# Zero-padded mixing matmuls, a longer warm-up and filler matmuls in the first stage of a decoder layer

**Profiler page.** How to read it: one execution, slowest core, us unless ns; L and a number is a source line. 1 busy time by engine, 2 the same in 40 slices (tenths; PEclk the granted TensorE clock), 3 DMA queues, 4 the chain that set the end, 5 groups by cost and what they waited for, 6 DMA issues and landing times.

```text
span 74.4 us, 1293 instructions; the slowest of 8 cores (69.4 to 74.4 us)
## 1 busy us (share of the span) xinstructions
PE 66.8 (90%) x384; PEld 50.6 (68%) x384; DVE 47.5 (64%) x178; ACT 35.3 (47%) x105; POOL 27.6 (37%) x56
## 2 busy tenths in 40 slices
PE   4951999999999999999999689869999999999960
PEld 2311866326556967959765289449999999999940
DVE  0056850243615996882997974845999999576970
ACT  6000368806242677165346778012964294856300
POOL 4650300000004765872699985581000003347000
PEclk9999555555555559999999999999999999999999
DMA  0997999999920000000000000000000000000002
GB/s 4 213 175 261 279 316 286 335 347 327 352 117 0 0 0 4 0 9 9 0 0 0 0 0 0 0 0 9 0 0 0 0 0 4 9 0 0 0 0 71
DMA packets 2231, 5.81 MB, mean 78 GB/s; under 512 B 272, under 2 KB 912, under 8 KB 2224
## 3 DMA queue, kind: packets, MB, share of 16 engines
q1 hardware_dynamic: 2192, 5.73, 25.5%
q0 software_dynamic: 32, 0.00, 0.0%
HBM read 5.60 MB, written 0.13 MB: 77 GB/s over the span
## 4 chain that ended last, share of the span: by engine, by line
PE 77%; DVE 9%; DMA 6%; POOL 2%; issue 1%; SPq 1%; DVEq 0%
PE ps L1144 11%; PE ps L978 8%; PE ps L942 7%; DMA xnat<-in_x 6%; PE ps L1134 5%; PE ps L1133 5%; PE ps L1132 5%; PE ps L1102 3%; PE ps L1084 3%; PE ps L930 2%; DVE nmax L693 2%; DVE xn L541 2%; PE ps L931 2%; PE ps L960 2%; PE ps L958 2%; POOL rstd L325 2%
## 5 line engine op out<-in xcount | busy, mean ns | idle before, releaser
L355 POOL TENSOR_TENSOR wl<-wffn,wh 128x256 fp32r<-128x256 f32 x15 | 10.5, 728 | 1.2 <-ACT wh L428 1.2
L1144 PE MATMUL ps<-wffn,aa 128*128 128x128 f32 x72 | 10.5, 276 | 0.0
L1132 PE MATMUL ps<-xfh,wh 128*128 128x256 f32 x30 | 9.6, 319 | 0.0
L1144 PEld LDWEIGHTS ps<-wffn,aa 128*128 128x128 f32 x72 | 9.3, 192 | 0.2 <-DVE aa L855 0.2
L504 ACT ACTIVATE sg<-ps 128x256 f32<-128x256 f32 x16 | 5.9, 384 | 7.1 <-PE ps L1134 7.0
L1134 PE MATMUL ps<-xfh,wl 128*128 128x256 f32 x30 | 8.5, 285 | 0.0
L1133 PE MATMUL ps<-xfl,wh 128*128 128x256 f32 x30 | 8.5, 282 | 0.0
L855 DVE TENSOR_TENSOR aa<-sg,ps 128x256 f32<-128x256 f32 (+1 forms) x17 | 6.7, 399 | 1.4 <-PE ps L1144 0.7
L341 POOL TENSOR_TENSOR tot<-tot 128x128 f32<-128x128 f32 (+5 forms) x6 | 1.8, 296 | 14.5 <-DVE kq L606 14.5
L908 PE MATMUL ps<-junk 128*128 128x512 bf16 x19 | 6.2, 478 | 0.9 <-DVE junk L544 0.9
L871 DVE SCALAR_TENSOR_TENSOR xtok<-ps,r_tw,xtok 128x128 f32<-128x128 f32 x20 | 6.0, 344 | 0.8 <-PE ps L1144 0.8
(11 more groups left out here) (191 smaller groups left out, 134.1 us busy)
## 6 DMA issues: line engine op xcount, KB each, us to landing
wffn<-in_wffn SPq DMA_DIRECT2D x6, 576.0 KB, 11.7
proj<-in_proj SPq DMA_DIRECT2D x1, 497.0 KB, 6.6
post<-in_post SPq DMA_DIRECT2D x1, 416.0 KB, 7.5
early<-in_early SPq DMA_DIRECT2D x1, 279.0 KB, 4.6
ctxT<-in_ctxT SPq DMA_DIRECT2D x1, 256.0 KB, 7.9
xmix<-in_x_mix SPq DMA_DIRECT2D x1, 192.0 KB, 2.8
ints<-in_ints SPq DMA_DIRECT2D x1, 162.0 KB, 6.8
xnat<-in_x SPq DMA_DIRECT2D x1, 128.0 KB, 4.6
```

The costliest lines, as they stand in the source:

```text
L355: g.tensor_tensor(wl[:, e - WHOLE], wffn[:, e, 0:2 * C], wh[:, e - WHOLE].bitcast(F32), ALU.subtract).then_inc(wl_done, 1)
L1132: t.matmul(dst, hi, xfh[:], start=True, stop=False)
L1144: last = t.matmul(y_at(e, h), aa[:, e % DEPTH, tile(h)], wffn[:, e, 2 * C:3 * C], start=e <= E, stop=e != E)
```

**Timings so far.**

- time, median of 3 runs (lowest to highest): 76.58 us (75.97 to 76.63)
- span of the profiled execution, slowest core (core 7): 74.4 us
- time of the profiled execution itself: not recorded apart from the three runs
- spans of the 8 cores: 72.7, 73.5, 74.1, 74.2, 73.7, 73.9, 69.4, 74.4 us
- mean granted TensorE clock, core 6 and core 7: 0.926 and 0.862
- TensorE busy with matmuls, core 7: 66.8 us, 90% of the span
- VectorE, ScalarE, GpSimd busy, core 7: 47.5, 35.3, 27.6 us

**Computes.**

```python
x_last = jnp.concatenate([jnp.zeros_like(x[:, :1]), x[:, :-1]], axis=1)
b_a = x_last - x
xx = x + b_a * miu_x
h = jnp.tanh(xx @ A).reshape(5, B * T, 32)                 # A: 128 x 160
miu = jnp.einsum('smk,skc->smc', h, Bp).reshape(5, B, T, C) + lam   # Bp: 5 x 32 x 128
x5 = x[None] + b_a[None] * miu
w = td_miu + jnp.tanh(x5[0] @ tdA) @ tdB                   # tdA: 128 x 64, tdB: 64 x 128
k = x5[1] @ Wk.T * jnp.exp(jnp.minimum(w, 0.0))
v = x5[2] @ Wv.T
r = x5[3] @ Wr.T
g = jnp.tanh(x5[4] @ Wg1) @ Wg2                            # Wg1: 128 x 160, Wg2: 160 x 128
y = wkv6(r, k, v, w, u)                                    # the recurrence
```

**Change tried.**

- The matmuls of the mixing stage whose weights had 32 or 64 rows or columns are widened to 128 by 128: `bp`, `hT`, `w1`, `g1b`, `tdA`, `tdB` and `Wg2b` are zero-padded, and the last 32 columns of A and of Wg1 are read as the last 128.
- `bp` and `hT` are cleared on GpSimd, `rp` and `at` now on VectorE; the load of `bp` is issued by ScalarE's queue, after its clearing.
- The warm-up has 16 matmuls of 512 columns in place of 10, and nine calls of `warm` put 18 matmuls of 256 columns into the mixing stage.
- VectorE normalises the three mixing tiles before it waits for x; ScalarE's tanh for w comes ahead of its third group of mixing tanh, and the centring of `wq` comes after the decay, r and k; `miu` of g comes after the products for r and k.

```diff
@@ -63,7 +63,7 @@
 EARLY, NEARLY = _offsets((("ident", P), ("shift", NS * SRC), ("A", NS * LR), ("cols", 10)))
-PROJ, NPROJ = _offsets((("tdA", TDR), ("tdB", C), ("WkT", C), ("WrT", C), ("WvT", C), ("Wg1", GR), ("Wg2a", C), ("Wg2b", C),
+PROJ, NPROJ = _offsets((("tdA", C), ("tdB", C), ("WkT", C), ("WrT", C), ("WvT", C), ("Wg1", GR), ("Wg2a", C), ("Wg2b", C),
                         ("hsel", NH)))
@@ -110,7 +110,7 @@
         xnat = sb("xnat", [P, NK, C])
-        bp = sb("bp", [LR, NS, C])
+        bp = sb("bp", [P, NS, C])
         proj = sb("proj", [P, NPROJ])
@@ -129,7 +129,7 @@
         xx = sb("xx", [C, NS * SRC])
-        hT = sb("hT", [LR, NS, SRC * NS])
+        hT = sb("hT", [P, NS, SRC * NS])
         xT = sb("xT", [C, S + 1])
@@ -139,9 +139,9 @@
         wqc = sb("wqc", [C, C])
-        w1 = sb("w1", [TDR, S])
+        w1 = sb("w1", [P, S])
         g1a = sb("g1a", [P, S])
-        g1b = sb("g1b", [LR, S])
+        g1b = sb("g1b", [P, S])
         gg = sb("gg", [C, S])
@@ -207,7 +207,7 @@
         d_w = [sem(f"d_w{k}") for k in range(EX // WCH)]
-        init_p, mask_done = sem("init_p"), sem("mask_done")
+        init_p, init_v, mask_done = sem("init_p"), sem("init_v"), sem("mask_done")
         ln_st, ln_mv, ln_ve, ln_xn = sem("ln_st"), sem("ln_mv"), sem("ln_ve"), sem("ln_xn")
@@ -296,7 +296,6 @@
             sp.dma_start(xnat[:], x_v).then_inc(d_x, 16)
-            sp.dma_start(bp[:], bp_d).then_inc(d_bp, 16)
             sp.dma_start(proj[:], proj_d).then_inc(d_proj, 16)
@@ -315,8 +314,8 @@
             g.memset(xT[:, 0:1], 0.0).then_inc(init_p, 1)
-            g.memset(rp[:], 0.0).then_inc(init_p, 1)
-            g.memset(at[:], 0.0).then_inc(init_p, 1)
+            g.memset(bp[:], 0.0).then_inc(init_p, 1)
+            g.memset(hT[:], 0.0).then_inc(init_p, 1)
@@ -379,6 +378,10 @@
             act.preload_act_table(ACT.Exp)
+
+            act.wait_ge(init_p, 3)
+            act.dma_start(bp[0:LR], bp_d).then_inc(d_bp, 16)
+            act.wait_ge(init_p, 4)
             for k in range(MT):
@@ -390,31 +393,30 @@
                 for i in range(NS):
-                    src = bank[HB[q]][i * LR:(i + 1) * LR, 0:n] if i < P // LR else bank[HB[q]][0:LR, S:S + n]
-                    last = a.activation(hT[:, s0:s1, :].rearrange("m s (t i) -> m (s t) i", i=NS)[:, :, i], src, ACT.Tanh)
+                    src = bank[HB[q]][i * LR:(i + 1) * LR, 0:n] if i < P // LR else bank[HB[q]][P - LR:P, S:S + n]
+                    last = a.activation(hT[0:LR, s0:s1, :].rearrange("m s (t i) -> m (s t) i", i=NS)[:, :, i], src, ACT.Tanh)
                 last.then_inc(h_done, 1)
...
             tanh_of(1)
+            act.wait_ge(w1_pe, 1)
+            a.activation(w1[:], bank[3][:, 0:S], ACT.Tanh).then_inc(w1_done, 1)
             tanh_of(2)
-            act.wait_ge(w1_pe, 1)
-            a.activation(w1[:], bank[3][0:TDR, 0:S], ACT.Tanh).then_inc(w1_done, 1)
-
+            act.wait_ge(w2_pe, 1)
+            a.activation(dec[:], bank[3][:, S:2 * S], ACT.Exp, bias=col["td_miu"]).then_inc(dec_done, 1)
+
+            act.wait_ge(r_pe, 1)
+            act.wait_ge(init_v, 2)
+            for n in range(NH):
+                a.activation(rp[head(n), :, n, :], bank[4][head(n), 0:S].rearrange("p (k t) -> p k t", k=NK), ACT.Copy).then_inc(r_done, 1)
+            act.wait_ge(k_done, 1)
+            a.activation(kq0[:], kq[:], ACT.Copy).then_inc(kq0_done, 1)
             act.wait_ge(d_post, 16)
...
             a.activation(wqc[:], W["wq"], ACT.Identity, bias=wq_mean[:, 1:2]).then_inc(wq_step, 1)
-            act.wait_ge(w2_pe, 1)
-            a.activation(dec[:], bank[3][:, S:2 * S], ACT.Exp, bias=col["td_miu"]).then_inc(dec_done, 1)
-
-            act.wait_ge(r_pe, 1)
-            act.wait_ge(init_p, 4)
-            for n in range(NH):
-                a.activation(rp[head(n), :, n, :], bank[4][head(n), 0:S].rearrange("p (k t) -> p k t", k=NK), ACT.Copy).then_inc(r_done, 1)
-            act.wait_ge(k_done, 1)
-            a.activation(kq0[:], kq[:], ACT.Copy).then_inc(kq0_done, 1)
             act.wait_ge(mq_pe, 1)
@@ -430,7 +432,7 @@
             a.activation(g1a[:], bank[7][:, 0:S], ACT.Tanh)
-            a.activation(g1b[:], bank[7][0:LR, S:2 * S], ACT.Tanh).then_inc(g1_done, 1)
+            a.activation(g1b[:], bank[7][:, S:2 * S], ACT.Tanh).then_inc(g1_done, 1)
             high(9, 10)
@@ -542,6 +544,8 @@
             v.memset(junk[:], 0.0).then_inc(junk_done, 1)
+            v.memset(rp[:], 0.0).then_inc(init_v, 1)
+            v.memset(at[:], 0.0).then_inc(init_v, 1)
             own = lambda t: xnat[:, t, :]
@@ -554,14 +558,10 @@
             with_eps(LN_MIX + 1, MT - 1)
+            normed(0, LN_MIX, 1, mix)
+            normed(1, LN_MIX + 1, MT - 1, lambda t: mix(1 + t))
             dve.wait_ge(d_x, 16)
-            for t in range(NK):
-                row_stats(LN_OWN + t, own(t))
-            normed(0, LN_MIX, 1, mix)
-            for t in range(NK):
-                mean_variance(LN_OWN + t)
-            with_eps(LN_OWN, NK)
-            normed(1, LN_MIX + 1, MT - 1, lambda t: mix(1 + t))
+            moments(LN_OWN, NK, own)
@@ -580,7 +580,7 @@
             dve.wait_ge(own_done, 1)
-            dve.wait_ge(init_p, 4)
+            dve.wait_ge(init_p, 2)
             v.tensor_tensor(dx[:], xT[:, 0:S], xT[:, 1:], ALU.subtract).then_inc(dx_done, 1)
@@ -908,7 +908,7 @@
             pe.wait_ge(junk_done, 1)
-            warm(10, 7)
+            warm(16, 7)
@@ -921,6 +921,7 @@
                 t.matmul(bank[3 + k][:, 0:len(slots) * SRC], xn[:, LN_MIX + k, :], shift[:, c], start=True, stop=True).then_inc(mix_pe, 1)
+                warm(2, 7, S)
@@ -928,7 +929,7 @@
                 t.matmul(b[:, 0:n], A[:, 0:P], xx[:, s0 * SRC:s1 * SRC], start=True, stop=True)
-                t.matmul(b[0:LR, S:S + n], A[:, P:GR], xx[:, s0 * SRC:s1 * SRC], start=True, stop=True).then_inc(h_pe, 1)
+                t.matmul(b[:, S:S + n], A[:, GR - P:GR], xx[:, s0 * SRC:s1 * SRC], start=True, stop=True).then_inc(h_pe, 1)
@@ -942,24 +943,29 @@
             pe.wait_ge(d_bp, 16)
+            warm(4, 0, S)
             pe.wait_ge(h_done, 1)
...
             pe.wait_ge(d_proj, 16)
-            t.matmul(bank[3][0:TDR, 0:S], W["tdA"], xT[:, 1:], start=True, stop=False)
+            t.matmul(bank[3][:, 0:S], W["tdA"], xT[:, 1:], start=True, stop=False)
+            warm(2, 1, S)
+            pe.wait_ge(mixed_done, W_ + 1)
+            t.matmul(bank[3][:, 0:S], W["tdA"], mixed[:, W_], start=False, stop=True).then_inc(w1_pe, 1)
+            warm(2, 1, S)
             pe.wait_ge(h_done, 2)
             miu(R_)
-            pe.wait_ge(mixed_done, W_ + 1)
-            t.matmul(bank[3][0:TDR, 0:S], W["tdA"], mixed[:, W_], start=False, stop=True).then_inc(w1_pe, 1)
             miu(K_)
-            pe.wait_ge(h_done, 3)
-            miu(G_)
+            warm(2, 6, S)
             pe.wait_ge(w1_done, 1)
-            t.matmul(bank[3][:, S:2 * S], W["tdB"][0:TDR], w1[:], start=True, stop=True).then_inc(w2_pe, 1)
+            t.matmul(bank[3][:, S:2 * S], W["tdB"], w1[:], start=True, stop=True).then_inc(w2_pe, 1)
+            warm(2, 6, S)
             pe.wait_ge(x5_dve, 1)
...
             t.matmul(bank[6][:, 0:S], W["WkT"], x5[:, K_], start=True, stop=True).then_inc(k_pe, 1)
+            pe.wait_ge(h_done, 3)
+            miu(G_)
             miu(V_)
@@ -990,7 +996,7 @@
             level(2)
-            t.matmul(bank[7][0:LR, S:2 * S], W["Wg1"][:, P:GR], x5[:, G_], start=True, stop=True).then_inc(g1_pe, 1)
+            t.matmul(bank[7][:, S:2 * S], W["Wg1"][:, GR - P:GR], x5[:, G_], start=True, stop=True).then_inc(g1_pe, 1)
             level(3)
@@ -1010,7 +1016,7 @@
             t.matmul(bank[7][:, 0:S], W["Wg2a"], g1a[:], start=True, stop=False)
-            t.matmul(bank[7][:, 0:S], W["Wg2b"][0:LR], g1b[:], start=False, stop=True).then_inc(g_pe, 1)
+            t.matmul(bank[7][:, 0:S], W["Wg2b"], g1b[:], start=False, stop=True).then_inc(g_pe, 1)
@@ -1193,7 +1199,7 @@
             "tdA": g("L0_attn_tdA"), "tdB": g("L0_attn_tdB"), "WkT": g("L0_attn_Wk").T, "WrT": g("L0_attn_Wr").T,
-            "WvT": g("L0_attn_Wv").T, "Wg1": g("L0_attn_Wg1"), "Wg2a": g("L0_attn_Wg2")[:P], "Wg2b": g("L0_attn_Wg2")[P:],
+            "WvT": g("L0_attn_Wv").T, "Wg1": g("L0_attn_Wg1"), "Wg2a": g("L0_attn_Wg2")[:P], "Wg2b": np.concatenate([np.zeros((P - LR, C), np.float32), g("L0_attn_Wg2")[P:]]),
             "hsel": np.repeat(np.eye(NH, dtype=np.float32), HD, axis=0)}),
```

**After the run.** Faster: a run takes 7.7% less time than it did.

The kernel after takes 70.72 us (median of 4 runs, 70.11 to 71.70) against 76.60 us (75.97 to 76.69) for the kernel before on the same chip: a ratio of 0.923, 95% interval 0.915 to 0.932. In the profiled execution (70.35 us) the slowest core is core 0 with a span of 68.6 us, where core 7 had 74.4 us before. Medians and ranges here are of all runs; intervals leave disturbed runs out.

What follows compares the result with a forecast made beforehand. The prediction took TensorE at half its clock as the bound. Gains of 1.2 us (start), 6.4 us (stretch) and 1 us (first levels), less 2.5 us given back, summed as 76.58 - 8.6 + 2.5 = 70.5 us, range 68.0 to 75.5 us.

Steps and rivals of the forecast that it cites:

- What bounds it: TensorE at half clock between 7 and 28 us: On core 7, first mixing transpose at 7.15 us to first level product at 23.07 us, first levels at half clock until 28 us.
- The 9.5 us: Stretch from first mixing transpose to first level product: 15.9 us becomes about 9.5 us if full clock holds, -6.4 us.
- The load of x leaves the head of the chain, start near 5.9 us, 1.2 us won: Head of the chain: without the load of x, first transpose starts near 5.9 us, behind the longer warm-up, -1.2 us.
- Zero rows and columns add no work, as a matmul is paid by its moving columns: Padded matmuls: zero rows and columns add no work to the path, since moving columns set a matmul's cost.
- Padding and fillers together make the activity dense, which holds the clock: Mixing stage: zero rows and columns and the fillers make TensorE's activity dense; -6.4 us if the full clock holds.
- The first levels gain 1 us: First levels of the recurrence, at half clock until 28 us before, gain perhaps 1 us.
- 2.5 us given back to ScalarE's tanh, VectorE's mixing, fillers and late falls of the clock: About 2.5 us against the gain: tanh and mixing bound the stretch, fillers delay products, the slowest core may lose its clock.
- The rival: the clock falls in spite of the fillers, 78.9 us: Mixing stage: clock falls, 18 fillers cost 3.5 us against 1.2 us won, about 78.9 us; slower had chance 0.10.

**Why the forecast of 70.5 us held, and where its steps failed.**

The measured 70.72 us lies 0.2 us from the forecast and well inside its range. The main cause of the gain is the zero-padding of the mixing matmuls to the full array: added alone to the kernel before (with the clearing and the load that go with it) it gave 70.28 us against 76.02 us, as much as the whole change. It works in two ways, and the first is the larger:

- The clock. With narrow products the cores that lost the full clock at 7 to 9 us had it back only at 25 to 28.5 us; with padded ones at 10.8 to 15.4 us.
- The spacing of the products. A padded coefficient product is followed by the next product sooner, by 0.19 us at full clock and about 0.26 us at half, as the next weight load starts beside the running product instead of with the next one. On a core whose clock fell at 8.6 us this was worth 1.3 us up to the third coefficient product, and 3.3 us followed with the return of the clock. Where the clock held in any case, with a warm-up of 16 and the old orders, the stretch from the first transpose to the first level product took 9.6 us with narrow products and 9.2 us with padded ones: 0.45 us.

The longer warm-up is the second part of weight: alone it gave 72.41 us. With the padding it gave 68.98 us, which is better than the whole change; with the new orders of work added to these two the kernel took 70.25 us.

Point by point:

- **What bounds it: TensorE at half clock between 7 and 28 us.** Right. The products of the stage take 0.59 us after where they took 1.22 us, and the distance from the first transpose to the first level product fell from 15.9 to 12.3 us on the slowest core; the forecast had 9.5 us plus an allowance of 2.5. The 9.5 us themselves, worked out from the one core that lost its clock late, were sound: the kernel before with the warm-up of 16 took 9.6 us on the three cores that kept the clock.
- **The load of x leaves the head of the chain, start near 5.9 us, 1.2 us won.** Failed. The start came at 6.44 us on the slowest core, 0.7 us earlier: 16 warm-up matmuls themselves keep TensorE until about 6.4 us. Ten had taken 3.88 us from 0.94 us on, and 16 at that rate would end at 7.1 us (an estimate), so 5.9 us did not follow from the rows. And the load of x, 6.14 us up to 7.79 us, still stands in the chain, because VectorE waits for it ahead of the first mixing input instead of ahead of the normalising. With VectorE's old order put back the kernel took 70.26 us, no more than with the new.
- **Zero rows and columns add no work, as a matmul is paid by its moving columns.** Right that they add nothing, but incomplete: narrow products cost more than padded ones. In the kernel after a padded one took 0.43 us from start to start, and with the padding left out a narrow one took 0.62 us, with the same 256 moving columns. The Trainium skill, "TensorE: Matmul & The Clock Gate", section "Why this matters for your kernels", has a single matmul with 32 rows take as long as one with 128; for products in a row the rows here differ, and the measurement decides.
- **Padding and fillers together make the activity dense, which holds the clock.** Half wrong: the padding did it, the fillers were not needed. Without the fillers the kernel took 70.25 us. With the warm-up of 16 alone, TensorE was busy 5.1 to 5.6 of the 6.00 us from 7 to 13 us, and five of eight cores then fell to half clock; with the padding added it was busy only 4.3 to 5.3 us of them, and all eight kept it. With fillers, new orders and narrow products (72.53 us) it held through the stage as well, so the fillers or the orders may stand in for the padding. The same page, section "What's actually happening", says that the clock is throttled by default and released by activity. Busy time as the profile counts it did not release it here: on core 0 of the kernel before TensorE was busy without a gap from 9 us on and stayed at half clock until 25 us, and the measurement decides. Why narrow products did not bring the clock back stays open.
- **The first levels gain 1 us.** Right: 1.1 us.
- **2.5 us given back to ScalarE's tanh, VectorE's mixing, fillers and late falls of the clock.** No row stood behind the size, which was about right: 12.3 us instead of 9.5. The largest causes were only in part those named. In the new order VectorE waits for the coefficient product for g and mixes g before it forms the key that releases level 0, 1.26 us on the path. The fillers cost about 0.6 us of the stretch (10.8 us with them, 10.2 us without, median of the eight cores). On the slowest core x also landed late, at 7.79 us. Late falls did occur (two of eight cores, mean clock 0.975, 68.1 and 68.2 us against 67.2 to 67.6 us for most of the others). Padding and the long warm-up with the old orders and no fillers took 68.98 us, 1.3 us less than the same with the new orders (70.25 us).
- **The rival: the clock falls in spite of the fillers, 78.9 us.** It did not come about, and the fillers were not what stood against it. The longer warm-up was a second safeguard: alone it gave 72.41 us, losing the clock on five of eight cores between 13.8 and 15.3 us.

So the sum came out partly by luck. The start was forecast 0.5 us too large and the stretch, with the allowance, 0.3 us too large (3.9 us against 3.6); about 0.4 us won elsewhere, which the forecast did not have, made up for half of it. The 2.5 us were a guess that fitted. The rows of the core that had kept its clock longest, not the reasons given for why the clock would hold, carried the forecast.

Left open: whether the fillers or the new orders held the clock in the kernel without padding; whether the fillers cost anything in the time of the whole kernel (70.25 us without and 70.72 us with them, in overlapping runs); which of the new orders of TensorE and ScalarE brings the late falls; and the clearing and the load that go with the padding, which no kernel had alone.

**What to carry to other kernels.**

When TensorE runs at half clock while its busy share is near 100%, look at the shapes: narrow matmuls can be the reason, and here filling them with zeros to 128 by 128 cost a clearing and no time on the path. Test each part of such a bundle alone, since two safeguards hide each other when one is left out, and a reordering that comes with them can cost what another part wins: follow every engine's fixed order up to the release of the next stage. A core that escaped the trouble in the profile before shows what its removal is worth.

**What the hardware showed unexpectedly.**

A granted clock of 1.00 in the records doesn't prove that TensorE ran at full speed. Core 1 of the kernel before is recorded so in the list of cores, with a coefficient product as slow as on core 7 in its timeline (cores 3 and 4 are alike):

```profile
core 1: 73.5 us, clock 1.000
```

```profile
11.58 1.22 PE L942 MATMUL ps<-hT,bp 32*128 x2
```

The Trainium skill, "TensorE: Matmul & The Clock Gate", section "Seeing it yourself", calls the clock gate's trace events unreliable; this case's trace agrees (1.22 us at a recorded 1.00, 0.69 us where the product really ran at full clock). Durations of a known shape are the safer reading.

Among cores whose records show the clock lost at 7 to 9 us, it came back by 15.4 us at the latest with padded products and at 25 to 28.5 us with narrow ones. In the kernel before the products from those for r and k on, from 19 to 20 us, are mostly full 128 by 128 matmuls, and the clock came back 6 to 9 us after their start.
